# Laying out anew the side work of the first scan in an eight-core kernel of four fused layers

### Which function is being tuned?

```python
# x: (16, 96, 32, 32) float32; four layers, each followed by a normalisation over groups of 3 channels
# layer 1: convolution with a generated 55x55 kernel, through Fourier transforms
xf = jnp.fft.rfft2(x, s); kf = jnp.fft.rfft2(k[0], s)
y = jnp.fft.irfft2(xf * kf[None], s)
y = y[..., Kh // 2:Kh // 2 + H, Kw // 2:Kw // 2 + W] + bias * x
# layer 2: a state-space scan over the 1024 pixels, 192 channels x 16 states
xt = (x_flat @ W_in.T)[..., :192]                  # the other 192 columns: z_gate
x_conv = silu(causal_conv(xt, conv_w, taps=4) + conv_b)
dt, B_ssm, C_ssm = split(x_conv @ W_x.T)
delta = softplus(dt @ W_dt.T + 2 * b_dt)
h = exp(delta * A) * h + (delta * x_conv) * B_ssm  # for each pixel in turn
y = (h * C_ssm).sum(states) + D * x_conv
out = W_out @ (y * silu(z_gate))
```

### What does the change do?

It acts on the scan of image 0, at these steps (`q`):

| side work | before | after |
|---|---|---|
| broadcast of step 1 | step 1 | step 0, right behind that of step 0 |
| last two of image 1's four inverse row transforms | 0 and 1, whole | 1 to 4, in halves |
| their copies (`keep`, ScalarE) | 0, 1 | 2, 4 |
| softplus of image 0's second half (`step_sizes`, ScalarE) | 0 | 1, behind that step's exponential |
| inverse column transform (`back`) | 2, 3, in `py` | 6, 7, in the two spare banks |
| first skip term into `py` | 4 | 5, ahead of the sum over states |
| convolution added, statistics | 3 | 7 |
| mean, variance, normalise | 4, 5, 6 | 8, 8, 9 |
| four-tap convolution, quarters | 7, 8, 9, 10 | 10, 11 and 12, 13, 14 and 15 |
| silu | 8, 10 | 12, 15 |
| B, C and the low rank | 12, 13 | 16, 17 |
| step sizes (TensorE; ScalarE) | 14, 15; 15 | 18; 18 |
| delta times u, lower half (VectorE) | 16, 17 | 19, 20 |
| writes and stacks for image 1 (DMA) | 13, 15, 17, 19 | 18, 19, 19, 21 |
| gates | 21 | 21 |

```diff
-def inverse_rows(nc, env, b, n, bank):
-    for i in range(8):
+def inverse_rows(nc, env, b, n, bank, columns=range(8)):
+    for i in columns:
...
-        4: [("mean2", 0, 0)],
-        5: [("var2", 0, 0)],
-        7: [("conv0", 0, 0)],
-        8: [("conv0", 1, 1)],
-        9: [("conv1", 0, 0)],
-        10: [("conv1", 1, 1)],
-        12: [("low", 0, 0)],
-        13: [("low", 1, 1)],
-        14: [("step0", 0, 0)],
-        15: [("step0", 1, 1)],
+        8: [("mean2", 0, 0), ("var2", 0, 0)],
+        10: [("conv0", 0, 0)],
+        11: [("conv0", 1, 1)],
+        13: [("conv1", 0, 0)],
+        14: [("conv1", 1, 1)],
+        16: [("low", 0, 0)],
+        17: [("low", 1, 1)],
+        18: [("step0", 0, 0), ("step0", 1, 1)],
...
-DU_AT = (4, 16)
-CONV_INVERSE, CONV_BACK, ADD_CONV_AT = {0: 2, 1: 3}, {2: 0, 3: 1}, 3
+DU_AT = ((5, 16), (4, 16))
+CONV_INVERSE, CONV_KEEP, CONV_BACK, ADD_CONV_AT = {1: (2, 0), 2: (2, 1), 3: (3, 0), 4: (3, 1)}, {2: 2, 4: 3}, {6: 0, 7: 1}, 7
+CONV_PARTS = {10: ((0, 0, 0), (0, 0, 1)), 11: ((0, 1, 0),), 12: ((0, 1, 1),),
+              13: ((1, 0, 0), (1, 0, 1)), 14: ((1, 1, 0),), 15: ((1, 1, 1),)}
...
-        spare = [ps(f"spare{i}", [128, HALF]) for i in range(SPARE)]
+        spare_all = ps("spare", [128, L])
+        spare = [spare_all[:, i * HALF:(i + 1) * HALF] for i in range(SPARE)]
...
-        py_conv = py[0:C, :]
+        back_conv = spare_all[0:C, :]
...
-                        if q == 13:
+                        if q == 18:
                             write_bc(use, b + 1)
-                        if q == 15:
+                        if q == 19:
                             spread_bc(b + 1)
-                        if q == 17:
                             write_du(b + 1, 1 - par, 0)
-                        if q == 19:
+                        if q == 21:
...
+                inverse_rows(nc, env, 1, n, rot[n % 2]).then_inc(s_rot, 1)
+            def inverse_half(n, part):
+                if part == 0:
                     t.wait_ge(s_prod, 2 * len(CHUNKS))
-                if n >= 2:
                     t.wait_ge(s_rot_copied, n - 1)
-                inverse_rows(nc, env, 1, n, rot[n % 2]).then_inc(s_rot, 1)
-            def back(h):
+                mm = inverse_rows(nc, env, 1, n, rot[n % 2], range(4 * part, 4 * part + 4))
+                if part:
+                    mm.then_inc(s_rot, 1)
+            def back(use, h):
                 if h == 0:
                     t.wait_ge(s_rot_copied, INV)
-                mm = columns_back(nc, env, z, py_conv, (h,))
+                wait_read(t, use, "step1", h)
+                mm = columns_back(nc, env, z, back_conv, (h,))
...
+                        if name == "mean2":
+                            t.wait_ge(s_ct, 1)
...
+                def conv_part(c, h, part):
+                    if part == 0:
+                        wait(t, g2["normed"], b + 1, 1)
+                        wait_bank(t, use, f"conv{c}", h)
+                        conv(c, h, (0, 1))
+                    else:
+                        product(f"conv{c}", h, BANK[f"conv{c}", h])
...
+                def delta(q):
+                    c, g = SCAN[q]
+                    j, sel = 2 * c + g // PER_STACK, env["sel"][:, g % PER_STACK, :]
+                    if q % (NSCAN // 2) == 0:
+                        wait(t, s_stk[0], b, (c + 1) * 16 * 2)
+                    if q % (NSCAN // 2) == SECOND_STACK_AT:
+                        wait(t, s_stk[1], b, (c + 1) * 16 * 2)
+                    if b == 0 and q == 0:
+                        t.wait_ge(s_gate_read, 2)
+                    if b == 0 and q == 1:
+                        t.wait_ge(s_prod, 2 * len(CHUNKS))
+                    if q >= 2:
+                        wait_rows_free(t, b, q - 2)
+                    elif b:
+                        wait_rows_free(t, b - 1, NSCAN + q - 2)
+                    for h in range(2):
+                        mm = nc.tensor.matmul(pd[q % 2][:, half(h)], sel, dstk[j][:, half(h)], start=True, stop=True)
+                    mm.then_inc(s_bd.sem, 1)
...
+                def skip(q, c):
+                    if scan and q == DU_AT[b][c]:
+                        if b == 0 and c == 0:
+                            t.wait_ge(s_rot_copied, INV)
+                        skip_term(b, c, u[par][c])
...
+                    if scan and (b or q != 1):
+                        delta(q)
+                    if b == 0 and q == 0:
+                        delta(1)
...
+                    skip(q, 0)
...
+                    if b == 0:
+                        for c, h, part in CONV_PARTS.get(q, ()):
+                            conv_part(c, h, part)
+                        if q in CONV_INVERSE:
+                            inverse_half(*CONV_INVERSE[q])
+                        if q in CONV_BACK:
+                            back(use, CONV_BACK[q])
+                    skip(q, 1)
...
-                    if b == 0 and q in CONV_INVERSE:
-                        keep(CONV_INVERSE[q])
-                    if front and q == 5:
+                    if b == 0 and q in CONV_KEEP:
+                        keep(CONV_KEEP[q])
+                    if front and q == 8:
                         deviation("var2", st2)
                     if scan:
-                        if q == 0:
+                        if q == (0 if b else 1):
                             step_sizes(b, 1)
                     if front:
-                        if q in (8, 10):
-                            silu((q - 8) // 2)
+                        if q in (12, 15):
+                            silu((q - 12) // 3)
                     if tail and not scan and q == 8:
                         deviation("var3", st3)
                     if tail and scan and q == 9:
                         norm_pixels(acc[1 - par])
                     if front:
-                        if q in (12, 13):
-                            low_out(q - 12)
-                        if q == 15:
+                        if q in (16, 17):
+                            low_out(q - 16)
+                        if q == 18:
...
+                    if front and q == 8:
+                        spread(fc, g2, "mean2", st2)
...
-                        if q == 3:
+                        if q == ADD_CONV_AT:
                             gn_statistics(nc, fc, g2, x2[1 - par], st2)
-                        if q == 4:
-                            spread(fc, g2, "mean2", st2)
-                        if q == 6:
+                        if q == 9:
                             normalise(fc, g2, "var2", seq[:, KCONV - 1:], x2[1 - par][:], st2)
-                        if q == 16:
+                        if q == 19:
                             step_times_u(f, 0, uf)
-                        if q == 17:
+                        if q == 20:
                             lower(f, 0, use)
                 if front:
                     wait_read(v, use, "gate1", 1)

...
```

More of the change, by code:

```diff
@@ L1572, in inverse @@
                     t.wait_ge(s_prod, 2 * (len(CHUNKS) // 2))
-                if n == 2:
+                inverse_rows(nc, env, 1, n, rot[n % 2]).then_inc(s_rot, 1)
+            def inverse_half(n, part):
+                if part == 0:
                     t.wait_ge(s_prod, 2 * len(CHUNKS))
-                if n >= 2:
                     t.wait_ge(s_rot_copied, n - 1)
-                inverse_rows(nc, env, 1, n, rot[n % 2]).then_inc(s_rot, 1)
-            def back(h):
+                mm = inverse_rows(nc, env, 1, n, rot[n % 2], range(4 * part, 4 * part + 4))
+                if part:
+                    mm.then_inc(s_rot, 1)
+            def back(use, h):
                 if h == 0:
                     t.wait_ge(s_rot_copied, INV)
-                mm = columns_back(nc, env, z, py_conv, (h,))
+                wait_read(t, use, "step1", h)
+                mm = columns_back(nc, env, z, back_conv, (h,))
                 if h:
@@ L1685, in first_turn @@
                         for h in range(2):
-                            whole_conv(c, h)
+                            conv_part(c, h, 0)
+                            conv_part(c, h, 1)
                     for h in range(2):
@@ L1782, in add_tap @@
                     mm.then_inc(s_add.sem, 1)
-                for q in range(NSCAN):
[L1785 to L1802, removed]
+                def delta(q):
[16 more added lines that the diff above has]
+                    mm.then_inc(s_bd.sem, 1)
@@ L1821, in turn @@
                     for name, h, i in products:
-                        if name in ("conv0", "conv1"):
-                            whole_conv(int(name[-1]), h)
-                        else:
+                        if name not in ("conv0", "conv1"):
                             product(name, h, i)
-                    if b == 0 and q in CONV_INVERSE:
[L1827 to L1833, removed]
+                    if b == 0:
[6 more added lines that the diff above has]
+                    skip(q, 1)
             turns(t, turn)
```

(2 more changed lines are left out.)

### What did one profiled run look like?

The page is one execution under the profiler, slowest core; times in us unless marked ns, Lnnn a source line. Parts: engine busy times, 40 slices in busy tenths (PEclk is TensorE's granted clock), DMA queues, the critical chain, the costliest instruction groups (busy, mean ns, idle before and its releaser), DMA issues.

```text
span 480.2 us, 4356 instructions; the slowest of 8 cores (468.3 to 480.2 us)
## 1 busy us (share of the span) xinstructions
PE 381.3 (79%) x1421; PEld 183.2 (38%) x1421; DVE 357.5 (74%) x425; ACT 201.7 (42%) x281; POOL 165.1 (34%) x112
## 2 busy tenths in 40 slices
PE   2428999998778789998579793665927799969897
PEld 2104455432428533584223221221313455433643
DVE  3776837677766720556995999978999899998595
ACT  2565826779522413645236771465115411220100
POOL 0210002121200000025063465374428757990184
PEclk9999958999769979876779976786666789999999
DMA  6960420004000000694742589572816974400430
GB/s 147 197 160 0 111 56 0 0 2 119 0 1 1 1 0 0 175 223 113 182 114 62 138 220 245 126 203 61 207 48 160 235 190 116 103 0 0 115 114 35
DMA packets 17170, 47.78 MB, mean 100 GB/s; under 512 B 4749, under 2 KB 6443, under 8 KB 16927
## 3 DMA queue, kind: packets, MB, share of 16 engines
q1 hardware_dynamic: 17147, 47.49, 39.5%
HBM read 31.69 MB, written 2.62 MB: 71 GB/s over the span
## 4 chain that ended last, share of the span: by engine, by line
PE 26%; DVE 22%; issue 6%; ACT 5%; DMA 2%; POOL 1%; SPq 0%; DVEq 0%; POOLq 0%; ACTq 0%
DVE delta_rows L2043 9%; PE spare L1622 5%; DVE late L1357 5%; PE ysum L1603 4%; PE delta_rows L1801 2%; PE ysum L173 2%; PE spare L1780 2%; DVE late L2043 2%; DVE late L1425 2%; PE delta_rows L151 2%; DMA late<-du_scratch 1%; ACT delta_rows L1926 1%; PE spare L1655 1%; PE spare L1635 1%; PE ysum L1780 1%
## 5 line engine op out<-in xcount | busy, mean ns | idle before, releaser
L1409 POOL TENSOR_TENSOR late<-late,early 128x1024 f32<-128x1024 f32 x45 | 94.1, 2102 | 124.3 <-PE ysum L1603 69.1
L2043 DVE TENSOR_TENSOR_SCAN delta_rows<-delta_rows,late 128x1024 f32<-128x1024 f32 x42 | 96.1, 2288 | 22.0 <-ACT delta_rows L1926 19.1
L1926 ACT ACTIVATE delta_rows<-delta_rows,w_nega 128x1024 f32<-128x1024 f32 x48 | 52.0, 1088 | 119.5 <-PE delta_rows L1801 119.4
L1801 PE MATMUL delta_rows<-dstk,w_sel 96*128 96x512 f32 x96 | 45.3, 561 | 37.8 <-DVE late L1425 32.3
L1425 DVE TENSOR_TENSOR late<-delta_rows,early 128x1024 f32<-128x1024 f32 x41 | 50.2, 1223 | 1.3
L1801 PEld LDWEIGHTS delta_rows<-dstk,w_sel 96*128 96x128 f32 x96 | 19.0, 231 | 69.5 <-DVE late L1425 38.0
L1603 PE MATMUL ysum<-late,w_ysel 128*32 128x512 f32 x180 | 36.1, 732 | 0.0
L1622 PE MATMUL spare<-early,w_wconv 96*96 96x512 f32 x64 | 32.1, 656 | 1.0 <-DVE early L2097 1.0
L928 PE MATMUL h<-early,late 128*96 128x512 f32 x48 | 29.1, 691 | 4.5 <-DVE late L590 4.5
L1780 PE MATMUL spare<-late,w_wconv 128*128 128x384 f32 x80 | 27.8, 490 | 3.9 <-DVE late L1357 3.9
L602 DVE SCALAR_TENSOR_TENSOR early<-early,late,h 96x512 f32<-96x512 f32 x24 | 17.7, 737 | 14.5 <-ACT early L817 14.2
(11 more groups left out here) (245 smaller groups left out, 682.4 us busy)
## 6 DMA issues: line engine op xcount, KB each, us to landing
late<-du_scratch SPq DMA_DIRECT2D x48, 512.0 KB, 5.3
dstk<-early SPq DMA_DIRECT2D x16, 192.0 KB, 4.2
early<-late SPq DMA_DIRECT2D x21, 128.0 KB, 2.4
late<-late SPq DMA_DIRECT2D x4, 567.0 KB
early<-bc_scratch SPq DMA_DIRECT2D x4, 512.0 KB, 6.8
late<-late SPq DMA_DIRECT2D x4, 504.0 KB, 4.9
du_scratch<-early SPq DMA_DIRECT2D x4, 384.0 KB, 3.5
late<-late SPq DMA_DIRECT2D x2, 697.5 KB, 7.0
```

The lines of the kernel that those rows point to most:

```text
L1409: engine.tensor_tensor(hs[q % 6][:], du[q % 3][:], bst[par][:], ALU.mult).then_inc(s_dbu[k].sem, 1)
L1801: mm = nc.tensor.matmul(pd[q % 2][:, half(h)], sel, dstk[j][:, half(h)], start=True, stop=True)
L1926: nc.scalar.activation(pd[q % 2][:], pd[q % 2][:], ACT.Exp, scale=env["nega"][:, c * NG + g:c * NG + g + 1]).then_inc(s_da.sem, 1)
L2043: nc.vector.tensor_tensor_scan(state(img, q)[:], pd[q % 2][:], hs[q % 6][:], 0.0, ALU.mult, ALU.add).then_inc(s_h.sem, 1)
```

### How fast was the old version?

| | |
|---|---|
| time before, median of 2 runs | 477.74 us (476.13 to 479.34) |
| profiled execution, its own time | 481.94 us |
| its span (first to last instruction, slowest core, core 3) | 480.2 us |
| spans of the 8 cores | 468.3 to 480.2 us |
| mean granted TensorE clock, by core | 0.860 to 0.881 |
| busy on core 3 | PE 381.3 us (79%), DVE 357.5 (74%), ACT 201.7 (42%), POOL 165.1 (34%) |
| share of the chain that ended last, by engine | PE 26%, DVE 22%, issue 6%, ACT 5%, DMA 2%, POOL 1% |

### What did the forecast say?

VectorE was taken to bound the scan of image 0. Gross 13.1 us less 3.4, 1 and 0.5 us gave net 8 to 9 us, so 477.7 becomes 469 us, range 463 to 475.

### Faster or slower?

New time over old: 0.9824, so faster.

The kernel after took 0.9824 of the time before (95% interval 0.9771 to 0.9876), 1.8% less: 8.4 us of 477.7. The medians over all runs are 475.53 and 479.52 us; they also hold runs in which cores of one die ran at a lower clock, which the ratio leaves out. The profiled execution took 474.58 us, its span 472.8 us on its slowest core, core 5.

What follows compares the result with a forecast made beforehand.

Steps and rivals of the forecast that it cites:

- 13.1 us of waits: Scan of image 0: gross gain, all on the path, from the waits expected to go ahead of steps 1, 8 and 9.
- 4.9 us to be lost elsewhere: Three amounts taken back from the gross gain: 3.4 us contended VectorE work, 1 us late front, 0.5 us whole quarter.
- the 7.3 us ahead of step 1: Scan of image 0: VectorE's wait for the exponential of step 1, expected to go entirely, 7.3 us.
- the 5.8 us at steps 8 and 9: VectorE's waits of 1.9 and 3.9 us behind four-tap convolution quarters, expected to go with smaller pieces at later steps.
- the 3.1 us at the gates (step 22): VectorE's wait for an exponential ahead of step 22, expected to stay at 3.1 us because the gates are not moved.
- 3.4 us for VectorE's work meeting GpSimd's: Adding the convolution and normalising fall where GpSimd works: 1.7 us lost on each, 3.4 in all.
- 1 us for the late end of image 1's front: Image 1's front work ends three steps later, so its stacks and first tiles may land late: 1 us lost.
- later writes and loads that hold up image 1's scan by some 7 us: Steps 18 to 23: crowded writes, stacks and loads, part of the strongest opposing case of 480 us; no separate chance given.
- 0.5 us for the whole quarter at step 10 at a low clock: Step 10: the convolution quarter left whole may still stall at a low clock, 0.5 us lost.
- new waits in steps 2 to 9: Scan of image 0: new waits of 5 us, part of the strongest opposing case of 480 us; no separate chance given.

### Why was the prediction right, and which of its steps was not?

I predicted 469 us, 1.8% under the 477.7 us before, with a range of 463 to 475; measured was a ratio of 0.9824, which is 469.3 us. The total was right, but partly by errors that cancel: 13.1 us of waits were to go and 4.9 us to be lost elsewhere; 7.2 us of waits went, and next to nothing was lost elsewhere.

**The main cause.** VectorE bounds the scan of image 0 and was held by late exponentials. Its idle time in that scan fell from 17.4 to 10.2 us (medians of the cores), the scan from 112.1 to 105.4 us. Two parts of the change made this, and each was shown on the chip. One is ScalarE's order at step 1: the exponential of step 1 now stands ahead of softplus. With that and TensorE's order undone, the scan of image 0 took 111.7 us and the kernel 0.9973 of before; with TensorE's order alone undone, 105.3 us and 0.9872. The other is the later front with the convolution cut into parts: by itself in the kernel before, it took the scan to 108.4 us (0.9946), and without the cutting, the kernel after took 116.3 us (1.0112).

The parts do not add up one by one. From 112.1 us, the later front brings the scan to 108.4; moving the end of the Fourier convolution and the skip term as well, with ScalarE's order as before, brings it back up to 111.7; ScalarE's new order then brings it down to 105.3. Whether the new order and the later front would do as well with the transforms left where they were was not run.

Point by point:

- *I expected the 7.3 us ahead of step 1 to go.* They went (no wait there on seven of eight cores, 0.5 us on one, and up to 1.0 ahead of step 2). The reason I gave was half right. I named two: the broadcast stood behind the whole inverse transform, and the exponential behind the copy and softplus. The broadcast's place is worth nothing measurable; what counts is the exponential's place on ScalarE. I also missed that softplus could not start early in any case: it waits for the DMA that still copies the last step sizes, until 3 us into scan 0. And the order alone, put into the kernel before with the transforms whole, brought 2.1 us of scan and no measurable time, because the wait moved to step 2, where the trace shows the copy waiting for a whole transform and softplus behind it.
- *I expected the 5.8 us at steps 8 and 9, where the four-tap convolution stood, to go.* **This step failed.** They went from there, but about 3.3 us came back ahead of steps 11 to 16 and 1.7 ahead of 18 and 19. Each silu and each softplus still brings ScalarE two table loads of 1.28 us between two exponentials: the end of one exponential and the end of the next lie 5.0 us apart across a silu, and a step of VectorE is only 3.5 us long. Cutting TensorE's work does not shorten ScalarE's.
- *I expected the 3.1 us at the gates (step 22) to stay, as they were not moved.* They fell to 1.5 us or less on every core, and about 1.3 us at steps 20 and 21 went with them. With the later front alone in the kernel before they fell too, so they belong to it. The trace suggests how: exponential 21 now ended 2.1 us ahead of its scan (core 5), against 0.4 us before (core 3), since VectorE had been held up at steps 18 and 19. That was not tested by itself. These 3.3 us in all (4.7 before, 1.4 after, steps 20 to 24) paid for most of the 5.0 us that came back above.
- *I took back 3.4 us for VectorE's work meeting GpSimd's, when the convolution is added and the image normalised.* Mis-sized: the net was 1.0 us. Adding the convolution went from 1.22 to 2.17 us and a 96-number subtraction from 0.16 to 1.20 on the mean of the cores, but normalising fell from 1.72 to 0.81: it had been the slow one before.
- *I took back 1 us for the late end of image 1's front.* Not paid. From image 1's first scan to the end the kernel took 155.4 us against 156.3. The risk that I named, later writes and loads that hold up image 1's scan by some 7 us, did not come about either.
- *I took back 0.5 us for the whole quarter at step 10 at a low clock.* Held in size: 0 to 1.2 us ahead of steps 11 and 12, part of the 3.3 us above, with the quarter at 5.5 us.
- *Not in my sum:* a new wait of 2.3 to 3.9 us ahead of step 6; I had named new waits in steps 2 to 9 only as a risk, without a place. The skip term, 3.0 us at a low clock, now stands in step 5 right ahead of the first sum over states, and GpSimd's inflow of step 6 reuses a tile that the sum frees. With the skip term a step earlier the wait fell to 1.2 us or less.

The sum by what was measured: 7.2 us less idle time, about 1 us more side work, about 0.9 us less behind, so some 7 us of the 8.4. The rest is within the interval of the ratio (5.9 to 10.9 us) and has no cause shown, and neither have the 0.9 us behind.

The Trainium skill, "ScalarE: Activation LUTs", What ACT_TABLE_LOAD costs, gives about 1283 ns for the load and 1380 ns more for a drain, 2.66 us for a switch of tables. The trace of the kernel after agrees on the load (1.28 us) and not on the rest: on core 5 silu ended at 271.48, the load for the exponential ran from 271.50 to 272.78, and the exponential started at 272.80 us, a switch of 1.3 us. By the Trainium skill's figure each switch would have cost twice as much here; the measurement decides.

The Trainium skill, "SBUF — State Buffer", Who interferes with whom, says that a VectorE operation with two inputs in SBUF contends with a GpSimd operation that reads SBUF, for a shared pair of ports that works as an exclusive lock. The trace of the kernel after agrees: on core 5 GpSimd's product ran from 249.54 to 251.54 us, and VectorE's subtraction on 96 numbers, issued at 249.61, took 1.94 us and so ended with it; it took 0.15 us on core 1, where GpSimd was idle then.

### What carries over to other kernels?

Before moving work on one engine, look at what its successor on the next engine stands behind: here the broadcast could stay where it was, and the exponential had to pass softplus. In a pipeline two tiles deep, cut side work so that what stands between two of the paced instructions is shorter than a step on the bounding engine; a piece that is too long is paid for again through the clock, when TensorE idles behind it. Cutting pieces removes no table switch, so count the switches on the engine that feeds the bounding one, and expect a wait that you remove early to return in part where they stand.

### What was not expected of the hardware?

- An operation on 96 numbers cost VectorE 1.7 to 1.9 us on the five cores where it met a GpSimd product of 2.00 us, and about 0.15 us on the other three. In a kernel with both engines busy, small statistics are not small.
- With the convolution in whole quarters, idle time on TensorE of 2.8 us was followed by a granted clock of 0.50 and a quarter of 6.50 us; with two of the quarters cut in half, idle time of 1.1 us at the same place was followed by 1.00 and 3.65 us. So cutting two pieces of 3.6 us in half was worth 10.9 us of scan.
- Cores of one execution reached the scan of image 0 between 201.9 and 212.3 us in the kernel before, on the same instructions. On the three cores that came after 209 us the granted clock of the first 100 us was 0.93, on the other five, all there by 204.3 us, 0.98 to 1.00.
